# A Mamba scan kernel: exponentials of the fourth block in two SBUF buffers, three C buffers, a lag of two

### What is the reference?

```python
# per direction; tokens in the order of a permutation; D_IN=512 channels, DS=16 states
xz = layernorm(u) @ in_proj; x, z = split(xz)
x = silu(conv4(x) + conv_b)
dt, Bs, Cs = split(x @ x_proj)
delta = softplus(dt @ dt_w + dt_b);  A = -exp(A_log)
def step(h, inp):                      # over 4096 tokens
    xt, dtt, Bt, Ct = inp
    dA = exp(dtt[:, :, None] * A)
    h = h * dA + (dtt * xt)[:, :, None] * Bt[:, None, :]
    return h, einsum('bds,bs->bd', h, Ct)
y = (ys + x * D) * silu(z);  y @ out_proj     # then the inverse permutation and a 1x1 convolution
```

### What was edited?

The exponentials of block 3, the one that GpSimd multiplies by C, are written to one of two SBUF buffers, chosen by the parity of the step, and the scan reads them there; the PSUM bank 3 of `da_ps` is no longer used. ScalarE waits for the scan of two steps back before it writes such a buffer. The ring of C buffers has three entries instead of four, and GpSimd multiplies by C for step g-2 after u x B of step g.

```diff
-B_RING, C_RING = 2, 4
+B_RING, C_RING = 2, 3
...
-C_LAG = 3
+C_LAG = 2
...
+        self.da_side = [c.take(T) for _ in range(2)]
...
+    def da(g, b):
+
+        return lay.da_side[g % 2] if b == BLOCKS - 1 else da_ps[:, b]
...
                     if g and b < vector_blocks(g - 1):
                         act.wait_ge(hc_vector, vector_times_c(g - 1, b))
-                    elif g:
+                    elif b == BLOCKS - 1 and g >= 2:
+                        act.wait_ge(scanned, BLOCKS * (g - 2) + b + 1)
+                    elif b < BLOCKS - 1 and g:
                         act.wait_ge(scanned, BLOCKS * (g - 1) + b + 1)
                     _, st, k = state_of(g, b)
-                    nc.scalar.activation(da_ps[:, b], delta(n, k), ACT.Exp,
+                    nc.scalar.activation(da(g, b), delta(n, k), ACT.Exp,
...
-            nc.vector.tensor_tensor_scan(h, da_ps[:, b], hb[g % RING][:, b], where[:, st, k:k + 1],
+            nc.vector.tensor_tensor_scan(h, da(g, b), hb[g % RING][:, b], where[:, st, k:k + 1],
```

### What does the profiler show before the change?

The page is one execution under the profiler, slowest core; times in us unless marked ns, Lnnn a source line. Parts: engine busy times, 40 slices in busy tenths (PEclk is TensorE's granted clock), DMA queues, the critical chain, the costliest instruction groups (busy, mean ns, idle before and its releaser), DMA issues. The chain is left out here.

```text
span 2075.7 us, 26751 instructions; the slowest of 8 cores (2049.2 to 2075.7 us)
## 1 busy us (share of the span) xinstructions
PE 1488.1 (72%) x8290; PEld 1010.0 (49%) x8290; DVE 1724.9 (83%) x1915; ACT 1523.6 (73%) x3302; POOL 1756.3 (85%) x706
## 2 busy tenths in 40 slices
PE   1666687767868676786877768777877767696672
PEld 1233555545555454555555545545555544555462
DVE  0068888989888998988999888979999988989992
ACT  3467677777777778787777869778787868787660
POOL 0078699888998989899998989989999989899993
PEclk9878797888978888897888889798888889799785
DMA  9769778788788878769888898879889899977442
GB/s 265 236 185 282 229 228 248 237 248 281 219 266 236 255 247 255 236 196 268 273 260 282 253 270 267 255 227 283 268 266 279 257 256 242 264 228 239 160 135 77
DMA packets 150543, 501.18 MB, mean 241 GB/s; under 512 B 20560, under 2 KB 30032, under 8 KB 150384
## 3 DMA queue, kind: packets, MB, share of 16 engines
q1 hardware_dynamic: 132240, 472.90, 76.0%
q10 hardware_dynamic: 14304, 20.06, 2.8%
q0 software_dynamic: 3840, 6.32, 1.2%
HBM read 484.53 MB, written 14.68 MB: 240 GB/s over the span
## 5 line engine op out<-in xcount | busy, mean ns | idle before, releaser
L1065 POOL TENSOR_TENSOR arena<-arena 128x2048 f32<-128x2048 f32 x256 | 1161.0, 4535 | 164.4 <-PE y_ps L638 106.5
L1124 DVE TENSOR_TENSOR_SCAN da_ps<-da_ps,arena 128x512 f32<-128x512 f32 x728 | 906.0, 1275 | 80.1 <-ACT da_ps L943 75.1
L943 ACT ACTIVATE da_ps<-arena 128x512 f32<-128x512 f32 x1024 | 688.6, 686 | 25.1 <-ACT arena L750 7.1
L638 PE MATMUL y_ps<-arena 128*128 128x128 f32 x4096 | 561.4, 294 | 101.1 <-POOL arena L1017 97.8
L638 PEld LDWEIGHTS y_ps<-arena 128*128 128x128 f32 x4096 | 509.4, 152 | 215.1 <-POOL arena L1017 113.9
L1130 DVE TENSOR_TENSOR arena<-da_ps,arena 128x512 f32<-128x512 f32 x728 | 468.9, 673 | 101.9 <-DMA arena<-bc_scr 101.6
L1124 DVE TENSOR_TENSOR_SCAN arena<-da_ps,arena 128x512 f32<-128x512 f32 x296 | 370.2, 1262 | 19.2 <-ACT da_ps L943 19.0
L1017 POOL TENSOR_TENSOR arena<-arena 128x512 f32<-128x512 f32 (+1 forms) x256 | 369.8, 1445 | 6.6 <-ACT arena L804 6.6
L587 PE MATMUL g_ps<-arena 128*128 128x512 f32 x512 | 282.8, 698 | 114.0 <-DVE arena L1103 105.0
L781 ACT ACTIVATE arena<-arena 128x1024 f32<-128x1024 f32 x192 | 201.6, 1050 | 75.4 <-DMA arena<-spiral_dram 55.0
L597 PE MATMUL g_ps<-arena 128*128 128x512 f32 x512 | 235.8, 605 | 15.6 <-ACT arena L725 15.4
(11 more groups left out here) (81 smaller groups left out, 1288.9 us busy)
## 6 DMA issues: line engine op xcount, KB each, us to landing
arena<-bc_scr SPq DMA_DIRECT2D x512, 512.0 KB, 6.7
arena<-spiral_dram SPq DMA_DIRECT2D x256, 512.0 KB, 9.0
arena<-despiral_dram SPq DMA_DIRECT2D x128, 512.0 KB, 8.7
tok_scr<-arena ACTq DMA_DIRECT2D x16, 512.0 KB, 7.1
xt_scr<-arena ACTq DMA_DIRECT2D x8, 512.0 KB, 10.4
arena<-xt_scr ACTq DMA_DIRECT2D x8, 512.0 KB, 6.7
arena<-in_proj_dram SPq DMA_DIRECT2D x2, 512.0 KB, 15.5
arena<-out_proj_dram SPq DMA_DIRECT2D x2, 512.0 KB, 12.3
```

The lines of the kernel that those rows point to most:

```text
L638: m = nc.tensor.matmul(sums_at(q, b % KH), hb[g % RING][:, b, q * P:(q + 1) * P], ident, is_transpose=True, start=False, stop=last, skip_g ...
L943: nc.scalar.activation(da_ps[:, b], delta(n, k), ACT.Exp, scale=a_neg[n // NCH][:, k, st:st + 1]).then_inc(da_ready, 1)
L1065: nc.gpsimd.tensor_tensor(hb[g % RING].rearrange("p (s k) t -> p s k t", s=2), both, rows_b, ALU.mult).then_inc(bu_ready, 1)
L1124: nc.vector.tensor_tensor_scan(h, da_ps[:, b], hb[g % RING][:, b], where[:, st, k:k + 1], ALU.mult, ALU.add).then_inc(scanned, 1)
```

### How fast was the old version?

| What | Value |
|---|---|
| Time, median of 3 runs (range) | 2095.49 us (2090.8 to 2141.29) |
| Profiled execution, its own time | 2077.57 us |
| Its span on the slowest core | 2075.7 us (cores 2049.2 to 2075.7) |
| GpSimd busy | 1756.3 us (85%) |
| VectorE busy | 1724.9 us (83%) |
| ScalarE busy | 1523.6 us (73%) |
| TensorE matmul busy | 1488.1 us (72%) |
| HBM traffic | 240 GB/s over the span |

### Did it help?

Change in run time: +19.2%.

The changed kernel takes 2494.38 us (median, 2492.24 to 2494.55) against 2093.14 us of the kernel before on the same chip: ratio 1.1923, 95% interval 1.1897 to 1.1948, so 19% slower.

What follows compares the result with a forecast made beforehand. GpSimd (busy 1756.3 us of 2075.7) and VectorE (1724.9) were taken to share the pace, with waits between them on top. From 2095 us, 15 us of VectorE's waits for exponentials came off: 2080 us, between 2045 and 2108.

Steps and rivals of the forecast that it cites:

- I expect the fourth scan to stay near 1262 ns: VectorE's scan of the fourth block, reading its exponentials from SBUF: duration expected to stay near 1262 ns.
- The strongest way to slower: GpSimd's 4535 ns multiplication beside an all-SBUF scan: 256 growing 5% each, 58 us, total 2150 us; over 2% slower 0.08.
- TensorE's waits for GpSimd's product should nearly vanish: Shorter lag hands the product over one step sooner: TensorE's 97.8 us of waits nearly vanish, VectorE regains some 15 us.
- their loads start no sooner and no later: Loads of C rows: each still freed right after u x B of step g-1, so they don't start sooner.
- TensorE's waits are mostly off the path: Most of TensorE's 97.8 us of waits for GpSimd's product was said to be off the path.
- the lag doesn't touch GpSimd's waits for TensorE's sums: GpSimd's largest wait, 106.5 us in 32 pieces for TensorE's sums, was said to be untouched by the shorter lag.
- GpSimd should rarely wait for the saved states: GpSimd's multiplication by C: rarely waits for saved states of step g-2, since its lead is near one step.
- The exponentials into SBUF, put at 20 or 30 ns more each and off VectorE's path: ScalarE's 256 exponentials into SBUF: may take 20 or 30 ns over 686, about 6 us, off VectorE's path.
- The looser wait of the fourth exponential buys nothing: ScalarE's wait before the fourth exponential: no gain, as ScalarE already waited for the previous step's scans to save states.

### Why was the prediction wrong?

It said 2080 us, 0.7% less than before, with 2045 to 2108 as the range; the kernel took 2494.38 us, 19% more. The main cause is one operand: the fourth block's scan on VectorE now has both inputs in SBUF, and such a scan waits at least for the end of the GpSimd instruction that is running when it starts. GpSimd was busy for 85% of the span before. All other scans kept one input in PSUM, and took as long as before. The fourth block's grew from 1.26 to 3.28 us on average, 256 times, 517 us of VectorE time; VectorE's other work and waits shrank by about 100 us, and the span grew by 417.

Point by point:

- **The fourth block's scan was put at no cost ("I expect the fourth scan to stay near 1262 ns"): the step that failed.** It measured 3280 ns. With the exponentials back in PSUM, and all else of the change kept, the scan took 1264 ns and the kernel about 2122 us; with nothing changed but a constant SBUF tile in place of the bank as that scan's input, the kernel before went to 2595.63 us (ratio 1.2352, 1.2292 to 1.2412). The changed kernel with the scan's result sent to PSUM and both inputs left in SBUF stayed at 2496.93 us: the inputs count, not the output.
- **The strongest way to slower: the right pair of engines, the wrong one delayed and the wrong size.** As its way to a slower kernel the prediction named a scan with all operands in SBUF beside GpSimd's long multiplication, which then takes 5% longer, 58 us in all. That multiplication grew by 1.2% (4535 to 4591 ns) and GpSimd's multiplication by C by 8% (1445 to 1560 ns); the scan grew by 160%. In these traces the engines do not slow each other in proportion: the one that comes second stops. GpSimd's instruction lasts 4.5 us and the scan 1.26, and GpSimd is nearly always in one, so the scan is the one that comes second: 229 of 256 scans on the slowest core. An estimate from the rows of before would have shown the size: a scan that starts at any moment of a step in which GpSimd runs one 4.5 us instruction and one of 1.3 in about 7.5 us (7.44 on average from one long instruction's start to the next) waits some (4.5 x 4.5 + 1.3 x 1.3) / (2 x 7.5), 1.5 us, which makes 375 us over 256 scans even if it never waits for more than one.
- **Why these two engines.** The Trainium skill, "SBUF — State Buffer", section "Who interferes with whom", states that VectorE and GpSimd share one pair of SBUF ports, that a VectorE instruction with two SBUF inputs contends with a GpSimd instruction that reads SBUF while one with at most one such input, outside the two-port modes, doesn't, and that whoever issues first holds the pair for the whole instruction. No run here shows the ports themselves. The traces agree with the other two statements: the scan took 1258 ns at the median beside a busy GpSimd with one input in PSUM and 2470 ns with none, and GpSimd's product took 5.05 us, not 4.5, when the scan came first. They also show a waiting scan being passed over: 21 of the 256 waited for two to four GpSimd instructions, up to 11.87 us.
- **"TensorE's waits for GpSimd's product should nearly vanish", worth 15 us: the gain did not come either.** The first half held: 97.8 to 19.7 us with the shorter lag, three C buffers and the exponentials in the old bank. The second did not: that kernel took 2119.49 and 2125.62 us, about 1.1% more than the kernel before beside it, not 0.7% less. VectorE's wait for exponentials was 85.6 us and not lower than 75.1, and VectorE waited longer for the rows of C (138.8 us, 101.6 before), where the prediction let their loads start no sooner and no later. Why they came later is not shown.
- **TensorE's waits are mostly off the path, and the lag doesn't touch GpSimd's waits for TensorE's sums: right.** With the exponentials back in PSUM 78 us of TensorE's waits had gone and the kernel was no faster; GpSimd's waits for the sums were 112.4 us, 106.5 before.
- **"GpSimd should rarely wait for the saved states" (the last columns of the scans, which ScalarE copies out): half right.** It waited 46.7 us in that same kernel, 6.6 before. In the changed kernel it was 344.3 us, mostly as a result of the late scans, since it fell to 46.7 us when the scan's input went back.
- **The exponentials into SBUF, put at 20 or 30 ns more each and off VectorE's path: right.** They took 712 instead of 686 ns, 7 us in all, on an engine that is busy 62% of the time.
- **"The looser wait of the fourth exponential buys nothing": no run contradicts it.** With a scan that had to wait, lag two and three C buffers, the time was 2494.38 us with the looser wait and 2492.91 us with the old one.

The three buffers and the lag of two, which by themselves cost about 1%, helped once the scan had to wait: with the SBUF input, four C buffers and a lag of three gave 2595.63 us, three and two gave 2492.91. GpSimd idled about as much before its two multiplications in both (546.0 and 509.9 us), but with the lag of two most of it came right behind the long one, 346.8 us against 62.3, and fewer scans were passed over, 24 against 40. That one follows from the other is argued from these counts, not shown by itself.

### What carries over to other kernels?

Before an operand of a VectorE instruction moves from PSUM to SBUF, count how many of its inputs then lie in SBUF and look whether GpSimd is busy beside it: with two, the scan here waited for whole GpSimd instructions, and that made 1.26 us into 3.28. The sign in a profile is a form whose minimum is its old duration and whose maximum is many times that, on an engine that reads as busy; lay its ends beside the other engine's on the timeline. Here one input kept in PSUM removed the wait entirely (no such scan over 1.29 us), and shorter GpSimd instructions only softened it (2494 to 2429.5 us, one execution; the longest scan still took 13.31 us). Only the scan was tried; other VectorE instructions with two inputs were not.

### What did the hardware show beyond that?

- A waiting scan was not always next in turn. In the changed kernel 21 of 256 waited through two to four GpSimd instructions that followed each other without a gap, and with the lag of three one scan took 17.53 us. It was never passed over where GpSimd paused; where it didn't, what decides is open.
- The wait is recorded as the waiting engine's busy time: VectorE read 90% busy, against 83% before, with the same 1915 instructions.
- The write side alone did not bring the wait: 296 scans that wrote to SBUF with one input in PSUM took 1264 ns on average, and the 256 that wrote to PSUM with both inputs in SBUF 3305 ns.
